# One block's norm moved behind the last front chain, the last group's weighings in a row, and a strip ring of 30 places

### What does this kernel compute?

```python
alpha = leaky_relu(a_src[src] + a_dst[dst] + a_edge, 0.2)
ea = jnp.exp(alpha - segment_max(alpha, dst)[dst])
attn = ea / (segment_sum(ea, dst)[dst] + 1e-16)
out = segment_sum(xp[src] * attn[:, :, None], dst)      # (6250, 8 * 32)
y = layernorm(x + out.reshape(n, 256) + bias) * gamma + beta
result = layernorm(x + y)
```

### What does the change do?

`STRIP_BATCHES = 6` makes the ring of strips 30 places long instead of 15: a batch of 5 strips waits for the matmuls of 6 batches before it, not of 3. The first 15 places are cleared ahead of the loop as before, each of the other three batches by its own memset in the loop, just before it is first built. One block is taken out of the table of closings: `held_back` is block 46, whose last tile is 803. Its sums go to t = 805, behind the last group's logits in Vector's list; the rest of its norm starts at t = 813, one after the last group's weights (t = 812), instead of 805. The last group's three weighings follow its weights at once (t = 812), where the second and third stood at t = 817 and t = 822.

```diff
--- before.py
+++ after.py
@@ -929,7 +929,8 @@
         QUAD = P // WINDOW
         assert GROUP // QUAD == 4 and SPAN_TILES % STEP == 0 and HELD % SPAN_TILES == 0
         rows = carve(HELD, XROW)
-        strips1 = carve(SPAN_TILES, STRIP)
+        STRIP_BATCHES = 6
+        strips1 = carve(STEP * STRIP_BATCHES, STRIP)
         hot = carve(GROUP, WINDOW)
         hotT = carve(4 * P)
         windows = carve(2, 4, QUAD * HEADS)
@@ -1369,8 +1370,15 @@
             block = phase.enter_context(nc.Block())
 
             closes_at = {CLOSES[c]: c for c in range(BLOCKS)}
+            before_logits, after_chain = START[-1] + LOGITS, START[-1] + WEIGHTS
+            held_back = next(c for c in range(BLOCKS) if before_logits - 3 <= CLOSES[c] < after_chain)
+            assert CLOSES[held_back + 1] > after_chain - RATIO + 1
+            del closes_at[CLOSES[held_back]]
 
             def due(t, lag):
+
+                if t == (before_logits if lag == RATIO else after_chain + lag - RATIO):
+                    return held_back
                 return closes_at.get(t - lag)
 
             begins_at = {first: q for q, first in enumerate(START)}
@@ -1486,7 +1494,7 @@
                         if t == OPENS[c]:
                             wait(pe, y1_made, c - 1)
                         at = strip_at(t, c)
-                        last = nc.tensor.matmul(SUM[c % 2][:, 0:XROW], strips1[:, t % SPAN_TILES, at:at + P], rows[:, held(t), :],
+                        last = nc.tensor.matmul(SUM[c % 2][:, 0:XROW], strips1[:, t % (STEP * STRIP_BATCHES), at:at + P], rows[:, held(t), :],
                                                 start=(t == OPENS[c]), stop=(t == CLOSES[c]))
                     last.then_inc(summed, 1)
                 general_pe(pe)
@@ -1529,7 +1537,7 @@
                 order = Order(dve, steps, 0)
 
                 def build_strip(b):
-                    at = STEP * (b % (SPAN_TILES // STEP))
+                    at = STEP * (b % STRIP_BATCHES)
                     n = min(STEP, USED - STEP * b)
                     nc.vector.tensor_tensor(strips1[:, at:at + n, LEAD_IN:LEAD_IN + REACH],
                                             CONST[:, 0:REACH].unsqueeze(1).to_broadcast([P, n, REACH]),
@@ -1607,7 +1615,7 @@
                 nc.vector.memset(windows, 0.0).then_inc(blank, 1)
                 order.did(nc.vector.memset(scan_a, 0.0))
                 order.did(nc.vector.memset(wraps, 0.0))
-                order.did(nc.vector.memset(strips1, 0.0))
+                order.did(nc.vector.memset(strips1[:, 0:SPAN_TILES, :], 0.0))
                 order.settle()
                 for b in range(3):
                     build_strip(b)
@@ -1630,14 +1638,22 @@
                     q = front_at(t, WEIGHTS)
                     if q is not None:
                         keep_weights(q)
-                        weigh(*pieces[piece_at[START[q]]])
+                        if q < FRONTS1 - 1:
+                            weigh(*pieces[piece_at[START[q]]])
+                        else:
+                            for piece in pieces:
+                                if piece[0] == q:
+                                    weigh(*piece)
                     n = piece_at.get(t + WEIGH_AHEAD)
-                    if n is not None and pieces[n][1] != START[pieces[n][0]]:
+                    if n is not None and pieces[n][0] < FRONTS1 - 1 and pieces[n][1] != START[pieces[n][0]]:
                         weigh(*pieces[n])
                     if t >= STEP and t % STEP == 1:
                         b = t // STEP + 2
                         if STEP * b < USED:
-                            dve.wait_ge(summed, STEP * (b - 2))
+                            if b < STRIP_BATCHES:
+                                order.did(nc.vector.memset(strips1[:, STEP * b:STEP * b + STEP, :], 0.0))
+                                order.settle()
+                            wait(dve, summed, STEP * (b - STRIP_BATCHES + 1))
                             build_strip(b)
                     c = due(t, RATIO)
                     if c is not None:
```

### What does the profiler show before the change?

The page is one execution under the profiler, slowest core; times in us unless marked ns, Lnnn a source line. Parts: engine busy times, 40 slices in busy tenths (PEclk is TensorE's granted clock), DMA queues, the critical chain, the costliest instruction groups (busy, mean ns, idle before and its releaser), DMA issues.

```text
span 2096.5 us, 27157 instructions
## 1 busy us (share of the span) xinstructions
PE 1743.1 (83%) x8553; PEld 1452.7 (69%) x8553; DVE 1032.6 (49%) x2649; ACT 478.4 (23%) x927; POOL 1533.6 (73%) x1634
## 2 busy tenths in 40 slices
PE   3799989989989989899487888888787888787886
PEld 2687877878777777777366666666666766576765
DVE  7832222222222222222357676676676676666675
ACT  1122222222222222222112222222222222312222
POOL 6777777777777777777577777777777777777771
PEclk8999999999999999999679888899898889888898
DMA  5566555665565655664445555555554555545551
GB/s 156 146 188 162 164 166 159 169 165 166 163 166 158 164 163 161 164 164 137 110 125 136 144 139 133 139 144 136 144 136 132 144 143 136 145 133 136 144 141 40
DMA packets 299650, 307.04 MB, mean 146 GB/s; under 512 B 190374, under 2 KB 247630, under 8 KB 299503
## 3 DMA queue, kind: packets, MB, share of 16 engines
q0 software_dynamic: 77424, 214.93, 37.4%
q1 hardware_dynamic: 220364, 88.49, 16.2%
q10 hardware_dynamic: 1714, 1.84, 0.4%
HBM read 277.60 MB, written 27.45 MB: 146 GB/s over the span
## 4 chain that ended last, share of the span: by engine, by line
PE 27%; DVE 14%; POOL 4%; issue 4%; ACT 2%; DMA 0%; DVEq 0%; POOLq 0%
PE bank L1489 22%; POOL arena L1388 4%; DVE arena L1545 3%; PE bank L1454 1%; DVE bank L1650 1%; DVE arena L1656 1%; DVE arena L1654 1%; ACT L1505 1%; PE bank L1446 1%; DVE arena L1678 1%; DVE arena L1676 1%; DVE bank L1673 1%; DVE arena L1534 1%; ACT bank L1513 1%; DVE arena L1557 1%
## 5 line engine op out<-in xcount | busy, mean ns | idle before, releaser
L1388 POOL DMA_INDIRECT arena<-xp_dram,srcT x831 | 787.1, 947 | 270.5 <-issue 234.7
L335 POOL DMA_INDIRECT arena<-in_x,arena x782 | 743.1, 950 | 249.1 <-issue 221.2
L1489 PE MATMUL bank<-arena 128*128 128x264 f32 x2622 | 722.2, 428 | 18.8 <-DVE arena L1545 18.8
L571 PE MATMUL bank<-arena 128*128 128x257 f32 x2524 | 634.6, 387 | 23.1 <-DMA arena<-in_x,arena 22.9
L1489 PEld LDWEIGHTS bank<-arena 128*128 128x128 f32 x2622 | 534.7, 213 | 117.2 <-DVE arena L1545 24.2
L571 PEld LDWEIGHTS bank<-arena 128*128 128x128 f32 x2524 | 460.5, 192 | 85.3 <-DMA arena<-in_x,arena 22.7
L736 DVE TENSOR_TENSOR arena<-bank,arena 128x312 f32<-128x312 f32 x196 | 94.6, 483 | 575.1 <-PE bank L571 575.0
L1545 DVE TENSOR_TENSOR arena<-arena,bank 128x1280 f32<-128x1280 f32 (+1 forms) x167 | 244.7, 1465 | 0.0
L1534 DVE TENSOR_TENSOR arena<-bank,relS 128x375 f32<-128x375 f32 x167 | 90.4, 542 | 82.0 <-PE bank L1489 82.0
L514 PE MATMUL bank<-ident,arena 128*128 128x128 f32 x294 | 61.6, 291 | 71.9 <-ACT arena L639 37.4
L506 PEld LDWEIGHTS bank<-v_edge,arena 128*128 128x128 f32 x832 | 109.3, 192 | 5.5
(11 more groups left out here) (177 smaller groups left out, 1532.7 us busy)
## 6 DMA issues: line engine op xcount, KB each, us to landing
arena<-in_edge_attr SPq DMA_DIRECT2D x51, 512.0 KB
arena<-adst_dram SPq DMA_DIRECT2D x887, 1.0 KB
arena<-xp_dram,srcT POOLq DMA_INDIRECT x831, 2.8
arena<-in_x,arena POOLq DMA_INDIRECT x782, 2.9
arena<-seg_dram SPq DMA_DIRECT2D x56, 192.0 KB
xp_dram<-arena SPq DMA_DIRECT2D x49, 132.0 KB
x_bias_dram<-arena SPq DMA_DIRECT2D x49, 128.0 KB
x_beta_dram<-arena SPq DMA_DIRECT2D x49, 128.0 KB
```

Of the source, the lines that this page charges most:

```text
L335: nc.gpsimd.indirect_dma_start(out=ring[:, r, t % BATCH, 0:D], out_offset=None, in_=x[:, :], in_offset=bass.IndirectOffsetOnAxis(ap=src0[: ...
L571: last = nc.tensor.matmul(SUM[c % 2][:, 0:D + 1], strips[:, t % STRIPS, at:at + P], ring[:, r, t % BATCH, 0:D + 1], start=(t == OPENS0[c]) ...
L1388: nc.gpsimd.indirect_dma_start(out=rows[:, held(t), :], out_offset=None, in_=xp_dram[:, :], in_offset=bass.IndirectOffsetOnAxis(ap=srcT[:, ...
L1489: last = nc.tensor.matmul(SUM[c % 2][:, 0:XROW], strips1[:, t % SPAN_TILES, at:at + P], rows[:, held(t), :], start=(t == OPENS[c]), stop=( ...
```

### What were the times without the change?

| | |
|---|---|
| median of three runs | 2102.78 us (2098.43 to 2103.84) |
| the profiled execution | 2098.18 us, its span 2096.5 us |
| GpSimd's gathers of the attention stage | 831, the first issued at 1014.1 us, the last at 2053.3 us |
| one gather | 0.95 us, and 0.30 us idle before it |
| busy share of the span | TensorE 83%, Vector 49%, ScalarE 23%, GpSimd 73% |

### Did it help?

New time over old: 0.9975, so close to no change.

The changed kernel takes 2096.12 us in the median of seven runs (2094.29 to 2099.02), the kernel before, timed beside it, 2102.23 us (2098.18 to 2103.84). The ratio is 0.9975, 95% interval 0.9966 to 0.9985: about 5 us, 0.25%, faster (the medians themselves lie 6.1 us apart). Forecast were 2099.3 us, a change of 0.17%, within a range of 2095.5 to 2102.5; the measured time lies 0.6 us above the lower end of that range.

What follows compares the result with a forecast made beforehand. GpSimd's gathers were taken to pace the stage, with only the 43 us behind the last movable; weights 3.2 (or 2.0) us earlier and 1.0 from the last weighing, say 3.5 together, made 2102.78 into 2099.3 us, between 2095.5 and 2102.5.

Steps and rivals of the forecast that it cites:

- The logits 1.4 us earlier: Last group, Vector: with block 46's sums moved behind them, the logits start when their look-up ends and are ready 1.4 us earlier.
- The sums between logits and scan, the scan 0.5 us later: Last group, Vector: block 46's sums, 2.2 us, now stand between logits and scan, so the scan starts 0.5 us later.
- What goes into the exponential ready 1.0 us earlier: Last group, Vector: without block 46's 1.7 us of mixing, the exponential's numbers are made at 2064.0 us, not 2065.0.
- The result and the table load taken from in front of the exponential: Last group, ScalarE: block 46's 0.60 us result and the 1.28 us table load no longer stand before the exponential.
- The weights back 3.2 us earlier, or 2.0 at the lower clock: Last group's transposed weights: back 3.2 us earlier, or 2.0 if TensorE takes tiles 808 to 810 at the lower clock.
- The wait for the last weighing worth 1.0 of its 1.53 us: TensorE at the end: its 1.53 us wait goes, but 1.0 counts, as block 48's sums wait for block 47's norm.
- Slower, if TensorE stays at the lower clock through the two-block tiles: Gap before the scan keeps TensorE at clock 0.57 through ten two-block tiles: 4 us more, about 2106; slower given 0.04.
- GpSimd paces the stage, and only the 43 us behind the last gather can move: Whole stage: 831 gathers, one every 1.25 us, held up by no engine; only the 43 us after the last can move.
- The longer strip ring worth nothing: Ahead of the end: three extra memsets, about 1.4 us each, and strips no longer waiting, given nothing since TensorE can catch up.

### Why was the prediction right, and where its reading was wrong?

Some words first. The edges are taken in tiles of 128, the tiles in groups of 15, and TensorE adds each tile into one or two blocks of 128 nodes. A group's weights come out of a chain over all engines: a look-up by small matmuls on TensorE, logits, a scan and what goes into the exponential on Vector, the exponential on ScalarE, and a transpose by TensorE that turns the weights back. A weighing is Vector's multiplication of five tiles of gathered rows by these weights. A block's norm follows its last tile: sums, normalizing, mixing, with a root on ScalarE.

**The main cause.** Of the 5 us or so by which the kernel became faster, 3.36 us are shown to come from its end: the stretch behind the last look-up is shorter because block 46's norm no longer stands in front of the last group's exponential, and because the last weighing no longer waits behind block 47's sums. From the last group's look-up to the end the trace shows 40.70 us before and 37.34 us after, 3.36 us less. Norm held back alone: 38.42 us (2.28 less). Weighings in a row alone: 39.64 us (1.06 less). Both, with the strip ring of 15 places: 37.42 and 37.47 us. The parts add up (2.28 + 1.06 = 3.34). The forecast was 3 to 4.2 us, likeliest 3.5, so mechanism and size were right for this stretch.

**What the times add to it.** Some 2 us of the gain thus lie ahead of the look-up and are not explained, and 2096.12 us came within 0.6 us of the lower end of the range. The times of the parts do not add up as the stretches do: with the norm held back alone the kernel took 2101.06 us beside 2100.24 before, with the weighings in a row alone 2101.55 us, neither of them faster, though their ends are shorter; with both and the short ring 2097.88 us, and on another chip 2098.61 beside 2102.03. What stands ahead of the look-up thus shifts by up to 2.5 us from kernel to kernel, in the mean of seven to twelve runs each; no run shows why.

**The logits 1.4 us earlier: right.** They end 2.12 us behind the look-up's start instead of 3.49: 1.37 us.

**The sums between logits and scan, the scan 0.5 us later: right.** 4.68 us instead of 4.14, 0.54 us later. Putting work behind the logits was not free; it paid only because more went from the steps that follow.

**What goes into the exponential ready 1.0 us earlier: 0.71.** The later scan left TensorE idle for 2.20 us (0.30 before), behind that the clock stood at half (0.50 from 2066 to 2070 us), and the small exchange matmuls took up to 0.57 us a pair instead of 0.36 to 0.44. Vector waited 0.34 us for the last of them.

**The result and the table load taken from in front of the exponential: right.** Before, ScalarE's 0.60 us result and a table load of 1.28 us stood there; after, the exponential starts 0.03 us behind Vector's last input, 2.89 us earlier than before, counted from the look-up. The Trainium skill, "ScalarE: Activation LUTs", section "What ACT_TABLE_LOAD costs", gives about 1283 ns for the load and about 1380 ns more for a drain at every switch of the set. By this trace the first figure agrees (1.28 us); a drain is not to be seen here, as before the change the load began 0.02 us behind the activation ahead of it, and the exponential 0.01 us behind the load.

**The weights back 3.2 us earlier, or 2.0 at the lower clock: the second.** They came back 1.94 us earlier (9.86 against 11.80 us behind the look-up). The term mis-sized was the 3.2: TensorE's tiles 808 to 810 stand ahead of the transpose in its list, took 2.99 us at a granted clock of 0.50, and held it for 1.0 us after the exponential was done. The cost was named, but as the side case. It was the likely one, and the trace before had shown it: there too these three tiles took 2.99 us (from 2061.87), as they do in all eight traces. At the pace of ten such records at the full clock, 2.49 us, these six would have taken about 1.5 us, an estimate, and been through before the exponential.

**The wait for the last weighing worth 1.0 of its 1.53 us: right.** Alone it gave 1.06 us. Block 48's sums then wait for block 47's norm on Vector; the two sums are 5.84 us apart, 5.9 forecast.

**Slower, if TensorE stays at the lower clock through the two-block tiles: did not come.** The granted clock was 0.65 between 2070 and 2074 us and 1.00 from 2074 us on. From the weights' transpose to block 47's sums, the stretch of the ten two-block tiles, it took 10.63 us, and 10.96 before. The price of this case was loosely added: 4 us more is 2103.3 us from the forecast and 2106.8 us from the time before, not 2106.

**"GpSimd paces the stage, and only the 43 us behind the last gather can move": wrong in its second half.** No gather is ever held up (each behind the first starts 0.3 us after the end of the one before it), but the end mostly does not hang on the last gather. In eight traces the last look-up started between 1.51 and 6.85 us behind it, and from the last gather to the end it took 39.20 to 45.27 us, with a spread larger than the gain. In the trace before, the chain of work that ended last meets a gather's landing for the last time at 1716.72 us; from there it runs over TensorE, Vector and ScalarE alone. Only in the two traces with the shortest distances, 1.51 and 2.27 us, did the last logits wait for gathered rows, 0.99 and 0.26 us.

**The longer strip ring worth nothing: right where it was measured alone, for another reason than given.** The forecast had it fall where TensorE can catch up. In fact it took 68.9 us of strip waits from Vector between 1080 and 2040 us, and Vector then waited 68.5 us more at three other places for the same TensorE. Alone it gave a ratio of 1.0000 (0.9991 to 1.0008). What stays open: the whole change was timed twice at 0.9975, the same without the longer ring at 0.9991 and 0.9986. Whether the ring adds up to 2 us together with the other parts is less than these runs resolve, since kernels that differ from the one before only behind the look-up shifted by as much. The traces speak for neither way that was thought of: the look-up came no earlier with the long ring (3.54 against 3.65 us behind the last gather, in the mean), and the mean granted clock of the whole change's runs is not higher (0.921, against 0.922 with the short ring).

### What carries over to other kernels?

Measure an edit of a kernel's end from an instruction that stands ahead of all the edited ones and is reached in the same way in both traces: here the last look-up gave each edit its worth in that stretch within some tenths of a microsecond, where the medians could not tell either part alone from nothing. It gives the worth of the stretch, not that of the kernel: what lay ahead of it moved the medians by as much. A wait that is taken out of an in-order list is only gone if the next wait on the same engine does not grow; add up the waits of that engine before and after. When work is moved off a chain, look at what comes to stand ahead of the chain's next step on each engine in turn, a table load on ScalarE and tiles at half clock on TensorE included.

### What did the runs show of the hardware?

The same program with the same gaps of 1.58 and 1.74 us on TensorE was granted 0.59 of the clock in one execution and 1.00 in the next, and one such group set the two executions 2.56 us further apart. The Trainium skill, "TensorE: Matmul & The Clock Gate", section "What's actually happening", says that the gate's watch runs freely and does not restart with a kernel, so that the point of transition varies. That it varies, these two traces agree; what makes it vary, no run here shows.

Such chances do not average out within one execution. In the two traces of the whole change, one program, the last look-up came 5.16 and 1.51 us behind the last gather, and the executions took 2099.02 and 2094.48 us. That is 3.65 us of difference from no edit at all, as much as the change is worth behind the look-up.
